# A new order of all steps in a fused linear-attention and mixture-of-experts kernel

**Profile.** The page is one execution under the profiler, slowest core; times in us unless marked ns, Lnnn a source line. Parts: engine busy times, 40 slices in busy tenths (PEclk is TensorE's granted clock), DMA queues, the critical chain, the costliest instruction groups (busy, mean ns, idle before and its releaser), DMA issues.

```text
span 322.0 us, 5706 instructions; the slowest of 8 cores (310.3 to 322.0 us)
## 1 busy us (share of the span) xinstructions
PE 274.1 (85%) x2291; PEld 250.2 (78%) x2291; DVE 167.3 (52%) x390; ACT 128.7 (40%) x242; POOL 87.2 (27%) x103
## 2 busy tenths in 40 slices
PE   0785199940999999999997999599999999999972
PEld 0575079930797999998996999489999999999971
DVE  3797759970689977957665642202222221223134
ACT  2934022420678687889337451221112132221110
POOL 7083012401103003204045068113032044431120
PEclk9999579995799999999999999969999999999999
DMA  6929999997101101302611222487489569795034
GB/s 145 201 53 160 132 148 204 205 149 164 35 0 35 35 6 33 100 3 65 231 35 59 75 62 90 88 255 260 201 279 362 242 217 328 266 335 210 18 98 131
DMA packets 23066, 45.99 MB, mean 143 GB/s; under 512 B 6560, under 2 KB 15776, under 8 KB 21120
## 3 DMA queue, kind: packets, MB, share of 16 engines
q1 hardware_dynamic: 19632, 19.00, 31.5%
q0 software_dynamic: 3264, 26.63, 22.8%
q10 hardware_dynamic: 144, 0.00, 0.0%
HBM read 36.87 MB, written 5.55 MB: 132 GB/s over the span
## 4 chain that ended last, share of the span: by engine, by line
PE 67%; DVE 8%; DMA 8%; SPq 5%; POOL 5%; ACT 3%; issue 2%; ACTq 0%; DVEq 0%
PE ring L539 34%; PE ring L534 20%; PE ring L560 3%; PE ring L565 3%; SPq L341 3%; PE ring L682 3%; PE ring L568 2%; POOL Wa_lo L478 2%; DMA kstack<-qk_parts 2%; POOL x_places L485 2%; DMA qstack<-m_rows 2%; PE ring L544 2%; DVE qk_parts L922 2%; DMA qstack<-x_places 1%; DMA x_rows<-x 1%
## 5 line engine op out<-in xcount | busy, mean ns | idle before, releaser
L478 POOL TENSOR_TENSOR Wa_lo<-raw_a,Wa_hi 128x512 fp32r<-128x512 f32 x32 | 42.2, 1332 | 126.0 <-ACT Wa_hi L742 125.9
L742 ACT ACTIVATE exps<-ring 128x512 f16<-128x512 f32 (+1 forms) x97 | 52.5, 612 | 49.8 <-PE ring L539 34.2
L534 PE MATMUL ring<-Wa_hi,xT_hi 128*128 128x256 f32 x128 | 38.1, 298 | 1.2 <-POOL Wa_lo L478 1.2
L983 DVE TENSOR_TENSOR exps<-exps 128x512 f16<-128x512 f32 x40 | 27.2, 687 | 22.0 <-ACT exps L742 21.8
L534 PE MATMUL ring<-Wa_lo,xT_hi 128*128 128x256 f32 x128 | 36.2, 283 | 0.0
L534 PE MATMUL ring<-Wa_hi,xT_lo 128*128 128x256 f32 x128 | 36.1, 282 | 0.0
L1085 DVE TENSOR_TENSOR exps<-ring,exps 128x512 f32<-128x512 f32 x15 | 10.4, 692 | 44.0 <-PE ring L539 44.0
L742 ACT ACTIVATE Wa_hi<-raw_a 128x512 fp32r<-128x512 f32 x32 | 19.6, 629 | 26.2 <-DMA raw_a<-wa 25.7
L876 DVE TENSOR_REDUCE minus_max<-ring 128x1 f32<-128x384 f32 (+3 forms) x56 | 26.4, 530 | 2.2 <-PE ring L568 2.2
L534 PEld LDWEIGHTS ring<-Wa_hi,xT_hi 128*128 128x128 f32 x128 | 24.4, 191 | 2.2 <-issue 1.6
L560 PE MATMUL ring<-kstack,qstack 96*128 96x256 bf16 (+3 forms) x64 | 16.5, 343 | 10.7 <-DMA kstack<-qk_parts 10.5
(11 more groups left out here) (207 smaller groups left out, 649.8 us busy)
## 6 DMA issues: line engine op xcount, KB each, us to landing
raw_a<-wa SPq DMA_DIRECT2D x32, 256.0 KB, 3.4
qk_parts<-we POOLq DMA_DIRECT2D x2, 1536.0 KB, 12.9
qstack<-we POOLq DMA_DIRECT2D x2, 1536.0 KB, 8.5
kstack<-we POOLq DMA_DIRECT2D x2, 1536.0 KB, 10.4
exps<-we POOLq DMA_DIRECT2D x2, 1536.0 KB, 11.9
x_places<-zeros SPq DMA_DIRECT2D x1, 1920.0 KB, 24.8
qstack<-x_places SPq DMA_DIRECT2D x15, 128.0 KB, 4.1
qstack<-qk_parts SPq DMA_DIRECT2D x12, 128.0 KB, 6.4
```

The lines of the kernel that those rows point to most:

```text
L478: last = nc.gpsimd.tensor_tensor(Wa[1][:, c % 2, j, :], raw_a[:, j, :], Wa[0][:, c % 2, j, :].bitcast(F32), ALU.subtract)
L534: last = nc.tensor.matmul(to, left(a, c), right(b, c), start=n == 0, stop=n == len(pairs) - 1)
L742: return nc.scalar.activation(to, src, func, **kw)
L983: last = nc.vector.tensor_tensor(lo, ex[:, Z_AT[s] % ER, :], hi, ALU.subtract)
```

**Old kernel.**

| what | before |
|---|---|
| time, median of 3 runs | 323.77 us (321.72 to 324.05) |
| profiled execution, span of its slowest core | 322.0 us |
| spans of the 8 cores in it | 310.3 to 322.0 us |
| PE busy | 274.1 us (85%), 2291 matmuls |
| DVE busy | 167.3 us (52%) |
| ACT busy | 128.7 us (40%) |
| POOL busy | 87.2 us (27%) |
| the chain that ended last | PE 67%, DVE 8%, DMA 8%, SyncE's queue 5%, POOL 5%, ACT 3% |

**Computes.**

```python
def A(x):                                   # linear attention, 32 heads of 64
    q, k, v = relu(x @ Wq), relu(x @ Wk), x @ Wv
    kv = einsum('bhsd,bhse->bhde', k, v)
    out = einsum('bhsd,bhde->bhse', q, kv) / clip(einsum('bhsd,bhd->bhs', q, k.sum(axis=2)), 1e-06)
    return out.reshape(b, s, 2048) @ Wo + bo

def F(x):                                   # causal softmax attention, 16 heads of 16, then experts
    xn = rmsnorm(x, w_ln1)
    q, k, v = xn @ Wq.T, xn @ Wk.T, xn @ Wv.T
    h = softmax(causal(q @ k.T / 4)) @ v
    x = x + h @ Wo.T
    xn = rmsnorm(x, w_ln2)
    top_logits, top_idx = top_k(xn @ Wr.T, 2)        # 2 of 8 experts, softmax of the two
    return x + sum_over_chosen(prob * (silu(xn @ Wg.T) * (xn @ Wu.T)) @ Wd.T)   # inner size 512
```

**Modification.** The list of steps is replaced by another one over the same 376 steps; nothing else differs. Steps of one kind keep their order among themselves. In TensorE's own list of 280 steps, the first transposed scores (a `zb`) were number 54 (counted from 0), and now (a `za`) are number 76; the steps of softmax attention end (last `AV`) at 150 and not at 163; `rank` is number 171 and not 183; the first `jT` is number 196 and not 201. On TensorE, between the first `kf` (the scores of the first half of the heads need it and the first `qf`) and the first scores stood `qf kf k v q v k`, and now stand `v kf q k qf vf vf q v k`. Between the first `mx` and the first transposed scores stood 6 TensorE steps (`k oT q sa sa sa`), and now 21 (among them `q k k v v`, four `o`, six `sb` and `sc` together). The bias sum `xb` on POOL moves from the start to behind 45 TensorE steps, `res` from behind `yf` into the experts' stage.

```diff
-    ln ln1 xs xn xn xs xs xb xs xn wf xn x2T x2T wf W xT xT W qf kf qf W kf k v W W q v k km sc W sc sb sb sa q kv sb
-    sa sb sa sa W sc k sa o o sa sa sb k v sb wf sb o o ew v W sb sa sc W mp sb W vf vf kv mx k oT q sa sa W sa zb sa
-    sc sc sc sa W za oT q zb za v o o sc zc o o sb v zb zc k sa sb za sb W q sb sa sb za zb oT sb AV sa zb W q za zc
-    kv sb k mp oT AV zb v za zc mx k za za zb y AV zb za zb y W o o za v zb zc o o W AV zb kv W za AV zb oT W q oT za
-    zc k q v zc AV za k za o o zb v zb o W o zc zb kv W q W oT za oT za AV q zb v y o AV o o ew foT o foT k yf W yf
-    rms res xm y W W W W v k oT mT mT kv logits oT q q rank top scatter scatter W W v o o scatter v o o scatter k k
-    scatter q oT oT kv W k scatter scatter y scatter y places v W k jT jT ew jT q ew G W U G U dn jT G o o ew jT U G
-    dn put ew dn U ew jT jT G dn put put o U o G dn U ew v G ew jT U kv put q dn jT G jT q ew U W put dn jT G dn U ew
-    G oT U oT dn ew put dn jT put G ew G jT U U dn put ew G jT U G put put jT ew dn o put o U dn G U put put o dn put
-    o dn oT oT put y y fin fin fin fin
+    ln ln1 xs xs xs xs wf xn xn xn xn x2T x2T W wf W xT xT W qf wf kf v kf q W W k qf vf vf q v k sb sb sb sa sa sc
+    sc sb sb sc kv k sa sa sc sa W o o o o sa sb v v sa sa sb sb sa xb k mp q sb sb kv oT oT sb sb mx sc W sa q sb sb
+    sb sb o o o o W W k k W v v q km sa sa oT oT sc za zc sa sa za sc W q zb W sc W kv zb sa zc za za sa zb y W zb AV
+    za zc mp za y W zb AV zc mx zb za k k ew zb zb AV za zb v W o o zc za v o o zb za AV za za zc kv zb zb k AV zb zc
+    zb q AV W za za za za zc zb zb k q AV W oT v v ew W AV W foT o oT o o foT o q W W yf yf rms xm oT oT q kv v mT mT
+    y logits y W W rank top W k k o o v o o scatter q q kv v scatter scatter scatter scatter scatter scatter v oT
+    scatter oT W k W k W o o o o q W kv k ew oT jT oT jT v jT q places G W U y G ew dn ew jT U G dn ew U jT jT jT put
+    put G U dn o o ew res dn o v G jT G o U U dn ew dn q G U ew ew jT jT jT y oT G put q dn U G k U oT ew G put dn
+    put put jT ew dn ew kv U jT jT put G U dn ew jT put dn ew o G G U U o o W dn G U put dn put put o G U dn dn put
+    put put put W oT oT y y fin fin fin fin
```

**Effect.** The kernel now needs 4.7% less time.

The new order takes 308.81 us, median of 5 runs (307.55 us the lowest), against 323.77 us. The ratio of the undisturbed runs to those of the kernel before is 0.9534, with a 95% interval of 0.948 to 0.959. The profiled execution has a span of 307.1 us on its slowest core (297.0 to 307.1 us over the eight). Some executions of each kernel had cores at a lower granted clock: the ratios leave these out, while the medians take in every run.

What follows compares the result with a forecast made beforehand. TensorE was taken to bound the kernel, busy 274 of 322 us. Gains of 4.3 + 11.4 + 3 + 3 = 21.7 us less 6 us given back made net 16 us, so 308 us, range 300 to 318 us.

Steps and rivals of the forecast that it cites:

- The first wait: TensorE's 10.5 us wait for the stack copies before the first scores; three more projections ahead were to take 4.3 us off.
- The second wait: TensorE's 11.4 us wait for the maxima before the first transposed scores; 15 more steps, put at 11 us, were to remove it.
- a side remark: Before the first transposed scores, SyncE's queue was stuck 8.11 us at a weight load ahead of the maxima's copies; fewer loads now.
- 3 us back from the granted clock: The granted clock, 0.79 in the window that held the maxima's wait, was to fall less, estimated at 3 us back.
- 3 us from the rows gathered for the experts: Of the 4.3 us wait for gathered rows, perhaps 3 us go, with more TensorE steps between `rank` and `jT`.
- 6 us given back among the exponentials: From first `za` to last `AV`, ScalarE at 61 us was to bind over TensorE's 58 us, losing about 6 us.
- The way to a slower kernel: ScalarE and VectorE delay TensorE 15 us or more among the exponentials, zero fill delays maxima's copies: 326 us; slower, chance 0.05.

**Why the prediction was right.**

The kernel was forecast at 308 us and took 308.81 us, and the main mechanism, two waits for DMAs that more work ahead of them fills, was the right one. That the sum came out so close is partly luck: one gain came out 2.8 us larger and two came out 2.9 and 3.9 us smaller than forecast, two smaller misses of 1.1 and 1.5 us helped, and neither the wait for a later memset nor the late copies among the exponentials were foreseen.

The main cause is the order of the first 80 us. With the new order up to the first transposed scores and the old order behind, the kernel took 310.7 and 312.3 us in two executions; the old order on the same chip took 324.2 us and the whole new one 308.81 us. TensorE's idle time in the first 80 us fell from 33.2 to 16.0 us on the slowest core, and from 29.8 to 15.9 us in the mean of the eight.

- **The first wait, for the copies that stack the parts of q and k ahead of the first scores, forecast to shrink by 4.3 us of 10.5: it fell by 7.1 us, to 3.4.** Three more projections before the first scores did what was counted on: TensorE had work until 32.8 us and not 28.7 us, 4.1 us more. The other 3.0 us is that the scores started earlier, at 36.2 and not 39.2 us. That part isn't all the order's: in two other kernels with the old start (the first expert's load moved back; the new end) it was 37.1 and 38.6 us.
- **The second wait, 11.4 us for the maxima ahead of the first transposed scores, forecast to go whole: it went, but 2.9 us came in its place.** The added steps were put at 11 us, with three projections among them; there are four, and TensorE's work between the maxima's matmul `mx` and those scores grew from 4.7 to 14.4 us, by 9.7 us. But the larger half was what the forecast told as a side remark, the queue stuck ahead of the maxima's copies: they stood ready for 8.2 us, from 64.2 us on, before SyncE issued them at 72.4 us. Now they go out at 60.6 us, right when they are written, because no weight load stands between them and the 1.9 MB zero fill ahead of them in SyncE's queue. With only three of the four loads moved, the last one still held the queue for 14.3 to 17.4 us and the wait stayed at 4.5 to 8.1 us; with the maxima moved 16 TensorE steps later, by when the queue was empty, it took 4.2 us from `mx` to the landed copies and only 2.2 us of waiting appeared. What the forecast missed is `km`, a memset of 6.9 us on VectorE that the new order puts just ahead of the transposed scores; TensorE waits 2.9 to 3.0 us for it on every core. Moved back ahead of the first scores, it left the time where it was (308.77 us): VectorE was then busy for 18.9 of the 20 us from 40 to 60 us, and TensorE waited 2.0 us for the maxima's reductions behind it.
- **3 us back from the granted clock: wrong, next to nothing came back.** TensorE's busy time weighted by the missing clock went from 8.2 to 9.1 us on the slowest core; the mean of the eight cores went from 6.6 to 5.9 us. Idle time halved, but not the number of pauses that are followed by half clock: 3 on every core before, and 2 to 5 after (5 on the slowest). The pause of 11.4 us was followed by 2.6 us of missing clock, and one of 2.3 us in the new kernel, at 291 to 293 us, by 1.7 us.
- **3 us from the rows gathered for the experts: the 4.3 us wait is gone** from the slowest core, and is 0.7 us at most on the others. All idle time from 160 us on fell by 4.1 us (3.1 us in the mean of the cores).
- **6 us given back among the exponentials because ScalarE binds: 4.5 us of idle time, from another cause.** Here the mechanism failed, not only the size. From the first transposed scores to the last `AV` (the product of the exponentials with v) it took 58.6 us (77.3 to 135.9), with TensorE busy for 54.0 and ScalarE for 50.7 us, where 58 and 61 us had been forecast. ScalarE released none of TensorE's longer waits there. What did was the second half's maxima: 3.5 us of waiting for their copies at 103 us, where the old order had none.

The chain of the kernel after shows this new wait (start us, us, what), and GpSimd's queue what went out 1 us ahead of the copies:

```profile
98.00 0.28 ACT m_rows L742
...
98.30 0.52 SPq L388
...
98.86 1.60 SPq L388
...
100.50 6.29 DMA qstack<-m_rows
...
106.83 0.50 PE ring L565
```

```profile
97.32 0.74 POOL L508 DMA_DIRECT2D qk_parts<-we  x1
```

`m_rows` is written at 98.3 us and its copies land at 106.8 us. TensorE's work between that `mx` and the scores that need it is not the difference: 5.7 us, two projections among it, and 6.2 us in the old order. The copies are: they took 5.8 to 8.8 us from issue to landing on the eight cores, and 1.7 to 1.9 us in the old order. In the new order the first expert's 1.5 MB load goes out 1 us ahead of them on every core, and from 101 to 103 us the DMA engines are busy at a share of 1.01. A weight load also stands 0.9 us ahead of them in SyncE's own queue, and no run parts the two. But with the new start and the old end, where neither is near, the copies took 1.7 to 1.9 us and there was no such wait, and with the expert's load moved back alone in the old kernel, where it left 9 us ahead of them on the slowest core, they took 1.7 to 2.2 us.

So: 7.1 + 8.5 + 4.1 us gained where 4.3 + 11.4 + 3 had been forecast, 0.9 us lost and not 3 us gained by the clock, and 4.5 us given back where 6 had been. That is 14.3 of the 14.9 us between the two profiles. The way to a slower kernel, that ScalarE and VectorE hold TensorE back by 15 us and the fill delays the maxima's copies, didn't happen: the fill goes out at 48 us in both orders and lands in 16.7 us, not 24.8. Part of that is the first expert's load, which the old order issued at 51.9 us: with it alone moved behind the second maxima the old kernel took 318.43 us (ratio 0.978, 0.963 to 0.993), with the fill landing in 19.9 us. How that gain and the one of the emptier queue share the 15 us isn't measured. The new end by itself brings nothing: on the old start the kernel took 329.87 to 331.95 us, as the steps that were to cover its waits had been done; on the new start it brings the last 2 to 4 us.

**What to carry to other kernels.**

When TensorE bounds a kernel and waits for a DMA, look at two distances, not one: how much work stands between the producer and the consumer, and what stands ahead of the copy in its queue. Here a copy of 8 KB waited 8 us, after its data was ready, behind a large fill and the weight loads that followed it, and an order that put no load between the two got that back. Look as well at what the other queues send at that time: a 1.5 MB load issued 1 us ahead of such copies goes with 5.8 to 8.8 us to landing where 1.7 to 1.9 us had been. When work is moved early to fill one wait, list the waits that it used to cover, and look at each pause, not at the sum of idle time, when pricing the clock.

**What the runs showed of the hardware.**

**A single load behind a large fill holds the issuing queue.** In the old order with three loads moved, the one 256 KB load behind the 1.9 MB fill held SyncE's queue for 14.3 to 17.4 us on the four cores with a granted clock of 0.954 or more; on the core with 17.4 us, the median issue of such a load from 40 to 80 us took 0.43 us.

**Short pauses can cost clock too.** In the kernel before, TensorE stood still for 11.4 us until 79.7 us (windows of 2 us; the figure ahead of the DMA share is the granted clock):

```profile
78.00:80.00 2.00, 0.30 (x2) 0.16 (x3) 0.00 (x0) 0.00 (x0) 0.31 (x1) 0.50 0.22 60
80.00:82.00 2.00, 2.00 (x12) 1.39 (x11) 0.34 (x1) 1.46 (x3) 0.00 (x0) 0.50 0.20 77
82.00:84.00 2.00, 2.00 (x10) 1.17 (x9) 2.00 (x4) 0.14 (x1) 1.26 (x1) 0.50 0.00 0
84.00:86.00 2.00, 2.00 (x10) 1.76 (x9) 2.00 (x5) 1.58 (x3) 0.00 (x0) 0.69 0.57 139
```

In the kernel after, it paused for 2.3 us within 290 to 294 us:

```profile
290.00:292.00 2.00, 0.89 (x9) 0.65 (x6) 0.43 (x1) 1.95 (x4) 1.21 (x3) 1.00 0.18 66
292.00:294.00 2.00, 0.79 (x7) 0.82 (x8) 0.86 (x2) 0.02 (x1) 1.06 (x1) 1.00 0.18 66
294.00:296.00 2.00, 2.00 (x12) 2.00 (x11) 0.00 (x0) 0.00 (x0) 0.00 (x0) 0.52 0.75 172
296.00:298.00 2.00, 2.00 (x14) 2.00 (x12) 0.15 (x1) 0.00 (x0) 0.00 (x0) 0.63 0.79 231
```

In 294 to 298 us the means are 0.52 and 0.63; the lower of the two levels is 0.5, which is 1.2 of 2.4 GHz. TensorE is busy all the time there: the clock falls after the pause is over. The missing clock costs 2.0 x 0.48 + 2.0 x 0.37 = 1.7 us there, and 2.0 x (0.50 + 0.50 + 0.31) = 2.6 us after the long pause. The page "TensorE: Matmul & The Clock Gate" of the Trainium skill, section "What's actually happening", says that "the default state is throttled, and activity releases the throttle". Both stretches agree: the granted clock comes back under steady work.

Not every such pause costs it. In the kernel before, TensorE paused for 0.46 and 1.55 us within 172 to 176 us, and the clock stayed:

```profile
174.00:176.00 2.00, 0.67 (x6) 0.67 (x7) 0.20 (x1) 2.00 (x5) 2.00 (x3) 1.00 0.37 128
176.00:178.00 2.00, 2.00 (x21) 2.00 (x19) 1.05 (x3) 0.74 (x2) 1.79 (x2) 1.00 0.64 160
```
